# Late additions of four experts straight into the output, in place of six experts' through a table and a merge

## The chip, the cores and the metric

One core of a Trainium2 chip runs the whole program in one launch. The metric is the device time of one execution in microseconds (us), the median over the runs. The profile is of one further execution; its times count from the start of its span.

## The reference, cut to what matters

A network of four parts is computed on 2048 tokens of 512 numbers. The first three (a quantised projection added to x, a gated block with weights from a table of 16 values, a state space scan) give x, and the fourth is a mixture of 32 experts, 8 chosen per token:

```
probs = softmax(xn @ gate_w); w, sel = top_k(probs, 8)      # xn: layer norm of x
w = w / sum(w)
# rows are gathered by expert, at most C of them for each expert
g = xg @ w_gate;  u = xg @ w_up                              # per expert
y = (silu(g) * u) @ w_down
out = zeros.at[t_slot].add(w_slot * y)                       # back to the tokens, summed
x = x + out
```

Sizes of the fourth part: 32 experts, hidden size 512, inner size 192.

## The kernel before, in words

The first stage (`front_block`) forms weights, the quantised part and the inputs of the scan. Its ScalarE also fills tables in memory with zeros, one DMA in every ninth slot of its order (`FILLS_AT`). The second stage (`mix_and_experts_block`) runs the gated block and the scan over four batches. Then come the experts, one after another, and the change lies there.

**Rows by expert.** GpSimd sends each token's normalised row eight times, by indirect DMA, into a table sorted by expert (`send`, L1581). An expert takes 576 rows of it, in five tiles: four of 128 rows and one of 64 (`NT`, `TILE_ROWS`). Expert e below 8 needs only the first e + 1 rounds of sending, so the experts start while GpSimd still sends.

**One expert.** SyncE's queue loads its weights (`load_raw`, L1436), its row tiles (`load_tile`, L1457) and the weights and token numbers of its rows (`load_meta`, L1445). TensorE transposes tiles (L1924), multiplies up (L1954) and down (L1977), each operand split into a high and a low part by ScalarE and VectorE. Its order is written out by hand: in the step of expert e it also transposes the tiles of expert e + 1 and makes the last three tiles down of expert e - 1. ScalarE scales each finished tile by its rows' weights into one of `YBUF` = 8 result buffers (`result`, L2203). A buffer is free again when what was done with it has landed.

**What becomes of a result.** While GpSimd still sends, ScalarE stores the results of the first `DEFER` = 6 experts back into the table of rows (`store`, L2212). From expert 6 on GpSimd adds each tile to the output by indirect DMA with addition (`add_result`, L1614). Two tiles of one expert never name the same token, but two experts may; so before an expert's five additions GpSimd waits until all earlier ones have landed (`all_out`).

**The stored results.** From expert 7 on SyncE's queue loads two stored tiles per expert (`load_late`, into `LATE` = 6 buffers), and GpSimd adds them behind the expert's own five to a second table, `late_sum`, which the first stage filled with zeros (`add_late`, L1625). The second table never meets the output's own additions, so these need no wait on them. After expert 22's additions (`MERGE`) everything has to land, and one DMA adds the whole table of 4 MB to the output (L1687); expert 23's additions wait for it.

**SyncE's waits.** `load_meta` of expert e waits until the additions of expert e - 4 have landed (L1285 is the line of the wait), and everything behind it in SyncE's queue waits with it.

Of the kernel before, what the change touches and what calls it, by code (L numbers as in the profile page):

```python
# [6 lines left out]
P = 128  # L7
F32 = mybir.dt.float32
# [4 lines left out]
ALU = mybir.AluOpType  # L13
# [3 lines left out]
NB, S, D = 4, 512, 512  # L17
# [54 lines left out]
def fill(eng, s, zero, i, n, filled):  # L72

    eng.dma_start(s["XG"][0:XROWS, :].rearrange("(p r) n -> p r n", p=P)[:, bass.ds(i, n), :],
                  zero[:, :].unsqueeze(1).to_broadcast([P, n, PITCH])).then_inc(filled, 16)
# [9 lines left out]
SLOTS = PAIRS * WHALVES  # L85
OH = 6
AHEAD = 4
FILLS_AT = range(4, 4 + 9 * 18, 9)
AHEAD_AT = 170
AHEAD_LOADS = 7  # L90
STATE_AT = 18560
# [68 lines left out]
def front_block(nc, d, s, filled, w_out, x1_out, ahead_in, ahead):  # L160

    with ExitStack() as ctx:
# [19 lines left out]
        e = sb("e_all", [P, DC, S], F32)  # L182
# [4 lines left out]
        zeros = sb("zeros", [P, PITCH], F32)  # L187
# [116 lines left out]
        def _(sp):  # L304
# [68 lines left out]
            for t in range(SLOTS + 8):  # L373
# [19 lines left out]
                    store_u(pb)  # L393
                if po == 0 and 0 < pb <= NB:
                    store_dt(pb - 1)
            sp.wait_ge(filled, 16 * (FILLS + 2))

        @block.gpsimd
        def _(pool):
# [185 lines left out]
        def _(act):  # L585
# [66 lines left out]
            def tasks_of_slot(t):  # L652
                if t % PAIRS == PAIRS - 1 and t < SLOTS:
                    evict(t // PAIRS)
                if t in FILLS_AT:
                    i = FILLS_AT.index(t)
                    if i > FILLS:
                        act.dma_start(s["LS"].rearrange("(p r) n -> p r n", p=P),
                                      zeros[:, 0:D].unsqueeze(1).to_broadcast([P, TILES, D])).then_inc(filled, 16)
                    else:  # L660
                        fill(act, s, zeros, i * FILL, FILL if i < FILLS else 1, filled)
                for m in range(DC):
                    if batch_at(t, TAP_AT[m]) >= 0:
                        first_tap(batch_at(t, TAP_AT[m]), m)
                    if batch_at(t, SILU_AT[m]) >= 0:
                        silu_of_conv(batch_at(t, SILU_AT[m]), m)
                if batch_at(t, LOW_AT + 1) >= 0:
                    low_rank(batch_at(t, LOW_AT + 1))
                for m in range(DC):
                    if batch_at(t, STEP_AT[m]) >= 0:  # L670
                        step_size(batch_at(t, STEP_AT[m]), m)
                for k in range(2):
                    if batch_at(t, EXP_AT[k]) >= 0:
                        exponent(batch_at(t, EXP_AT[k]), k)
                for k in range(2):
                    if batch_at(t, LN_AT[k]) >= 0:
                        logarithm(batch_at(t, LN_AT[k]), k)
# [246 lines left out]
TILES = NB * TT  # L924
# [3 lines left out]
FILL = 16  # L928
FILLS = XROWS // P // FILL
# [5 lines left out]
NT = -(-UNIT // P)  # L935
# [4 lines left out]
YBUF = 8  # L940
LATE = 6
MBUF = 4
DEFER = 6
META = 1 + E_N
LATE_PER = 2
AWAY = float(2 * XROWS)
EARLY = NB - 2
STAGED = 3
# [40 lines left out]
def mix_and_experts_block(nc, d, s, out, filled, w_out, x1_out, ahead_in, ahead):  # L989
# [4 lines left out]
    with ExitStack() as ctx:  # L994
        sems, over_sems = [], []

        def sem(name):
            sems.append(ctx.enter_context(nc.semaphore("late_" + name)))
            return sems[-1]
# [226 lines left out]
        y_stored = [sem(f"y_stored{q}") for q in range(YBUF)]  # L1226
        y_added = [sem(f"y_added{q}") for q in range(YBUF)]
        late_added = sem("late_added")
        merged = sem("merged")
        over_added = sem("over_added")  # L1230

        o_raw = over_sem("raw")
# [19 lines left out]
        out_rows = out.rearrange("b s n -> (b s) n")  # L1252
        xn_rows = s["XN"].rearrange("b s n -> (b s) n")
        LATE_TILES = NT * DEFER
        MERGE = DEFER + 1 + -(-LATE_TILES // LATE_PER)

        def wait_column(eng, k):

# [30 lines left out]

        def late_of_period(e):  # L1290

            k = e - DEFER - 1
            return range(max(0, LATE_PER * k), min(LATE_TILES, LATE_PER * (k + 1))) if k >= 0 else range(0)

        @block.sync
        def _(sp):
# [164 lines left out]
            def load_late(i):  # L1461
                q = i % LATE
                if i == 0:
                    all_out(sp, LATE_TILES)
                if i >= LATE:
                    sp.wait_ge(late_added, 16 * (i - LATE + 1))
                at, rows = row_of(i)
                sp.dma_start(yl[0:rows, q, :], s["XG"][at:at + rows, 0:D]).then_inc(late_in[q], 16)
                sp.dma_start(late_id[0:rows, q, :], s["XG"][at:at + rows, D:D + 2]).then_inc(late_in[q], 16)
# [14 lines left out]
            for e in range(E_N):  # L1484
                load_raw(e + 2)
                for j in range(NT):
                    load_tile(NT * (e + 1) + j + RING)
                for i in late_of_period(e):
                    load_late(i)
            sp.wait_ge(flag_ready, 1)  # L1490
            n = more_than_unit(sp)
# [19 lines left out]
                        sp.dma_start(over_meta[0:OVER_R, 2:4], w[:, 0:2]).then_inc(o_meta, 16)  # L1511
                need(sp, o_yout, E_N * OVER_T)
            sp.wait_ge(x3_out, 16 * NB)
            sp.wait_ge(filled, 16 * (FILLS + 2))
            all_out(sp, NT * E_N)
            sp.wait_ge(late_added, 16 * LATE_TILES)
            sp.wait_ge(merged, 16)

        @block.gpsimd
        def _(pool):  # L1520
# [63 lines left out]

            def send_waiting(w, first, end):
                if first == 0:
                    pool.wait_ge(filled, 16 * (FILLS + 2))
                    pool.wait_ge(waiting_in, 16 * w + 16)
                    pool.wait_ge(where_ready, w + 1)
                for j in range(first, end):  # L1590
                    k, n = divmod(j, STAGED)
                    send(w * STAGED + n, k, waiting[w][:, n, :])
# [26 lines left out]
            def add_late(i):  # L1619
                q = i % LATE  # L1620
                rows = TILE_ROWS[i % NT]
                if i > 0 and i % NT == 0:
                    pool.wait_ge(late_added, 16 * i)
                pool.wait_ge(late_in[q], 32 * (i // LATE) + 32)
                pool.indirect_dma_start(out=s["LS"],  # L1625
                                        out_offset=bass.IndirectOffsetOnAxis(ap=late_id[0:rows, q, 0:1].bitcast(U32), axis=0),
                                        in_=yl[0:rows, q, :], in_offset=None, bounds_check=NB * S - 1,
                                        oob_is_err=False, compute_op=ALU.add).then_inc(late_added, 16)
# [44 lines left out]
            for e in range(DEFER, E_N):  # L1673
                pool.wait_ge(meta_in[e % MBUF], 32 * (e // MBUF) + 32)
                if e > DEFER:
                    all_out(pool, NT * e)
                if e == MERGE + 1:
                    pool.wait_ge(merged, 16)
                for j in range(NT):
                    add_result(e, j)  # L1680
                for i in late_of_period(e):
                    add_late(i)
                    done = i + 1
                if e == MERGE:
                    pool.wait_ge(late_added, 16 * LATE_TILES)
                    all_out(pool, NT * e + NT)
                    pool.dma_start(out_rows.rearrange("(p r) n -> p (r n)", p=P), s["LS"].rearrange("(p r) n -> p (r n)", p=P),  # L1687
                                   accum_op=ALU.add, max_dma_last_dim=8192).then_inc(merged, 16)
            assert done == LATE_TILES
            pool.wait_ge(flag_ready, 1)  # L1690
            n = more_than_unit(pool)
# [1021 lines left out]
def build(nc, d, out, stage=None):  # L2713
# [7 lines left out]
        "X1": nc.dram_tensor("x1_store", [NB, S, D], F32).ap(),  # L2721
        "XN": nc.dram_tensor("xn_store", [NB, S, PITCH], F32).ap(),
        "XG": nc.dram_tensor("x_by_expert", [XROWS + P, PITCH], F32).ap(),
        "LS": nc.dram_tensor("late_sum", [NB * S, D], F32).ap(),
    }
    with ExitStack() as whole:

# [64 lines left out]
```

## Time and profile before

| what | value |
|---|---|
| median of 3 runs | 1835.95 us (1835.48 to 1837.2) |
| the profiled execution's own time | 1838.54 us |
| its span | 1836.8 us |
| TensorE busy | 1548.2 us (84%) |
| VectorE busy | 1312.9 us (71%) |
| ScalarE busy | 910.5 us (50%) |
| GpSimd busy | 798.9 us (43%) |
| additions to the output, L1614 | 130 of 1.60 us each |
| additions to the second table, L1625 | 30 of 2.13 us each |

A busy share is a mean over stages with different limits; what an edit is worth is read from its own stage. Busy time of GpSimd at an indirect DMA is that of issuing it; it lands later, without GpSimd. An idle time stands in brackets behind an instruction, with what ended it. The name given there is inferred, and where that engine had long been done it was another, often a DMA.

### The profile page before, as it was taken

The numbers are of one execution on the slowest core, as the hardware profiler recorded it, in microseconds if no ns is written. First come the engines' busy times: TensorE is split into PE (matmuls) and PEld (weight loads), VectorE is DVE, ScalarE is ACT, GpSimd is POOL, SyncE is SP. The second block draws the span as 40 slices with busy tenths as digits, with TensorE's granted clock in tenths as the row PEclk, the third lists the DMA queues.
The fourth block names the chain that finished last, engine by engine and source line by source line (L and its number), as shares of the span: only waits on it lengthen the run. The fifth ranks groups of instructions, "written<-read, shape, count | busy, mean of one in ns | idle before, by whom it ended". The sixth has DMA issues, their size and how long they took to land. (4 is left out here: it accounts for less than half of the span.)

```text
span 1836.8 us, 26417 instructions
## 1 busy us (share of the span) xinstructions
PE 1548.2 (84%) x9418; PEld 1317.3 (72%) x9426; DVE 1312.9 (71%) x1901; ACT 910.5 (50%) x1577; POOL 798.9 (43%) x485
## 2 busy tenths in 40 slices
PE   5866768678638986997799689978999999999896
PEld 4444455445438986896799679857888898989795
DVE  6776588775769989998999999744555555555452
ACT  3444544536344445344444534424666666665563
POOL 1010010010055456545679557556515676762545
PEclk9878878888769996998799789989999999999998
DMA  7988889986873491376169437759989999999876
GB/s 205 345 261 274 283 313 366 324 299 199 300 267 105 172 358 60 137 264 259 65 222 385 198 112 247 268 190 349 357 289 245 254 257 262 260 246 233 217 176 83
DMA packets 189014, 445.87 MB, mean 243 GB/s; under 512 B 42688, under 2 KB 44736, under 8 KB 178640
## 3 DMA queue, kind: packets, MB, share of 16 engines
q1 hardware_dynamic: 116112, 283.76, 46.0%
q0 software_dynamic: 31760, 74.48, 17.3%
q10 hardware_dynamic: 41008, 85.89, 13.0%
q8 instruction: 78, 1.28, 0.3%
q14 instruction: 56, 0.46, 0.1%
HBM read 246.97 MB, written 205.48 MB: 246 GB/s over the span
## 5 line engine op out<-in xcount | busy, mean ns | idle before, releaser
L1535 POOL TENSOR_TENSOR mix_st<-mix_Bb,mix_du 128x2048 f32<-128x2048 f32 x64 | 293.4, 4584 | 227.8 <-DVE mix_st L2398 208.3
L2390 DVE TENSOR_TENSOR_SCAN mix_st<-mix_YY,mix_st 128x512 f32<-128x512 f32 x256 | 311.8, 1218 | 35.0 <-ACT mix_YY L2055 34.7
L2055 ACT ACTIVATE mix_YY<-mix_dt,mix_A 128x512 f32<-128x512 f32 x256 | 177.0, 691 | 285.7 <-DVE mix_st L2390 285.4
L1614 POOL DMA_INDIRECT out_x<-moe_ys,moe_meta x130 | 207.8, 1599 | 198.1 <-ACT moe_ys L2203 120.1
L1747 PE MATMUL mix_G<-mix_xThi,mix_wup 128*128 128x256 f32 x1408 | 273.1, 291 | 16.9 <-issue 16.2
L1747 PEld LDWEIGHTS mix_G<-mix_xThi,mix_wup 128*128 128x128 f32 x1408 | 231.7, 199 | 19.7 <-issue 18.1
L1954 PE MATMUL mix_Dp<-moe_xhi,moe_whi 128*128 128x288 f32 x768 | 233.0, 303 | 1.5 <-ACT moe_xhi L2166 1.5
L1954 PE MATMUL mix_Dp<-moe_xlo,moe_whi 128*128 128x288 f32 x768 | 227.3, 296 | 0.0
L1954 PE MATMUL mix_Dp<-moe_xhi,moe_wlo 128*128 128x288 f32 x768 | 227.2, 296 | 0.0
L458 PE MATMUL front_L<-front_oh,front_pick 128*128 128x512 f32 x528 | 178.1, 475 | 45.2 <-ACT front_wst L605 28.8
L1773 PE MATMUL mix_YY<-mix_ident,mix_st 128*128 128x128 f32 x1024 | 148.7, 301 | 69.7 <-DVE mix_st L2398 69.7
L1747 PE MATMUL mix_G<-mix_xTlo,mix_wup 128*128 128x256 f32 x704 | 203.8, 289 | 0.0
L2540 DVE TENSOR_TENSOR moe_xlo<-mix_G,moe_xhi 128x512 fp32r<-128x512 f32 (+1 forms) x160 | 102.0, 638 | 139.2 <-ACT moe_xhi L2166 136.3
L1773 PEld LDWEIGHTS mix_YY<-mix_ident,mix_st 128*128 128x128 f32 x1024 | 129.1, 155 | 81.2 <-DVE mix_st L2398 44.7
L765 DVE TENSOR_SCALAR front_oh<-front_idx,front_kcol 128x1536 fp32r<-128x1536 int32 x176 | 176.6, 1048 | 13.9 <-PE front_L L458 10.3
L458 PEld LDWEIGHTS front_L<-front_oh,front_pick 128*128 128x128 f32 x528 | 110.0, 221 | 95.4 <-DVE front_oh L765 41.4
L2398 DVE TENSOR_TENSOR mix_st<-mix_st,mix_Cb 128x1024 f32<-128x1024 f32 x128 | 165.7, 1295 | 0.9
L1954 PEld LDWEIGHTS mix_Dp<-moe_xhi,moe_whi 128*128 128x128 f32 x768 | 145.2, 189 | 7.0 <-ACT moe_xhi L2166 1.8
L1954 PEld LDWEIGHTS mix_Dp<-moe_xlo,moe_whi 128*128 128x128 f32 x768 | 145.5, 189 | 2.3
L2530 DVE TENSOR_TENSOR moe_wlo<-moe_raw,moe_whi 128x768 fp32r<-128x768 f32 (+1 forms) x96 | 100.2, 1046 | 63.8 <-ACT moe_whi L2155 63.8
L1954 PEld LDWEIGHTS mix_Dp<-moe_xhi,moe_wlo 128*128 128x128 f32 x768 | 145.1, 189 | 0.0
L1747 PEld LDWEIGHTS mix_G<-mix_xTlo,mix_wup 128*128 128x128 f32 x704 | 140.1, 199 | 1.4
(260 smaller groups left out, 3057.8 us busy)
## 6 DMA issues: line engine op xcount, KB each, us to landing
x_by_expert<-front_zeros ACTq DMA_DIRECT2D x16, 4480.0 KB, 24.5
mix_wup<-w_halves SPq DMA_DIRECT2D x44, 1024.0 KB, 5.6
moe_raw<-in_ew SPq DMA_DIRECT2D x32, 1280.0 KB, 8.1
moe_xt<-x_by_expert SPq DMA_DIRECT2D x128, 256.0 KB, 7.8
mix_wdn<-w_halves SPq DMA_DIRECT2D x44, 512.0 KB, 7.1
front_idx<-in_idx SPq DMA_DIRECT2D x44, 384.0 KB, 9.1
w_halves<-front_wst SPq DMA_DIRECT2D x44, 384.0 KB, 8.1
mix_Bb<-bc_rows SPq DMA_DIRECT2D x16, 1024.0 KB, 10.5
```

The source lines that it names most:

```text
L458: last = nc.tensor.matmul(L[:, n, :], pick[:, j, :, :].rearrange("p a n -> p (a n)"), oh[:, t % OH, n * S:(n + 1) * S], start=(j == 0), st ...
L765: nc.vector.tensor_scalar(oh[:, t % OH, :], idx[:, h % 2, :], kcol[:, j:j + 1], None, ALU.is_equal).then_inc(onehot_made, 1)
L1535: nc.gpsimd.tensor_tensor(st[:, g % STBUF, :, :], Bb[:, q, :, :], du[:, k % 2, :].unsqueeze(1).to_broadcast([P, NG, S]), ALU.mult).then_in ...
L1614: pool.indirect_dma_start(out=out_rows, out_offset=bass.IndirectOffsetOnAxis(ap=meta[0:rows, e % MBUF, j, 0:1].bitcast(U32), axis=0), in_= ...
L1747: last = nc.tensor.matmul(G[:, i % 2, v, :], wup[:, j % UPBUF, part, v * D + c * P:v * D + (c + 1) * P], x[:, c, cols], start=(n == 0), st ...
L1773: last = nc.tensor.matmul(Y[:, t, :], st[:, g % STBUF, n, t * P:(t + 1) * P], ident[:, :], is_transpose=True, start=(q == 0 and n == 0 and ...
L1954: last = nc.tensor.matmul(Dp[:, m % 4, 0:HALF_U], w[:, e % 2, at:at + P], x[:, e % 2, c, cols], start=(n == 0), stop=(n == len(steps) - 1))
L2055: nc.scalar.activation(dA, dt[:, k % 2, :], ACT.Exp, scale=A[:, c, m:m + 1]).then_inc(da_ready, 1)
L2390: nc.vector.tensor_tensor_scan(r, dA, r, 0.0, ALU.mult, ALU.add).then_inc(scanned, 1)
L2398: nc.vector.tensor_tensor(r, r, Cb[:, l % GROUPS, own, :], ALU.mult).then_inc(prod_ready, 1)
L2530: nc.vector.tensor_tensor(wlo[:, e % 2, part[c]], raw[:, e % 2, part[c]], whi[:, e % 2, part[c]].bitcast(F32), ALU.subtract).then_inc(wlo_ ...
L2540: nc.vector.tensor_tensor(xlo[:, e % 2, :, at], T[:, n % 2, :].rearrange("p (c t) -> p c t", c=DC)[:, :, 0:rows], xhi[:, e % 2, :, at].bit ...
```

## The change

The results of the first four experts are put off, not of six. A put-off expert's five tiles are added together, straight into the output: behind the additions of experts 6, 9, 12 and 15, once these have landed. The next expert's additions wait until the late ones have landed. The second table, its fill and the merge are gone. SyncE's queue loads the stored tiles one step earlier, and its waits for free buffers count whole experts.

```diff
-FILLS_AT = range(4, 4 + 9 * 18, 9)
+FILLS_AT = range(4, 4 + 9 * 17, 9)
...
-                    if i > FILLS:
-                        act.dma_start(s["LS"].rearrange("(p r) n -> p r n", p=P),
-                                      zeros[:, 0:D].unsqueeze(1).to_broadcast([P, TILES, D])).then_inc(filled, 16)
-                    else:
-                        fill(act, s, zeros, i * FILL, FILL if i < FILLS else 1, filled)
+                    fill(act, s, zeros, i * FILL, FILL if i < FILLS else 1, filled)
...
-DEFER = 6
+DEFER = 4
 META = 1 + E_N
-LATE_PER = 2
...
         def late_of_period(e):
 
-            k = e - DEFER - 1
-            return range(max(0, LATE_PER * k), min(LATE_TILES, LATE_PER * (k + 1))) if k >= 0 else range(0)
+            i, rest = divmod(e - DEFER - 2, 3)
+            return range(NT * i, NT * i + NT) if rest == 0 and 0 <= i < DEFER else range(0)
...
                 if i >= LATE:
-                    sp.wait_ge(late_added, 16 * (i - LATE + 1))
+                    sp.wait_ge(late_added, 16 * NT * ((i - LATE) // NT + 1))
...
-                for i in late_of_period(e):
+                for i in late_of_period(e + 1):
                     load_late(i)
...
             def add_late(i):
                 q = i % LATE
                 rows = TILE_ROWS[i % NT]
-                if i > 0 and i % NT == 0:
-                    pool.wait_ge(late_added, 16 * i)
                 pool.wait_ge(late_in[q], 32 * (i // LATE) + 32)
-                pool.indirect_dma_start(out=s["LS"],
+                pool.indirect_dma_start(out=out_rows,
...
                 if e > DEFER:
                     all_out(pool, NT * e)
-                if e == MERGE + 1:
-                    pool.wait_ge(merged, 16)
+                pool.wait_ge(late_added, 16 * done)
                 for j in range(NT):
                     add_result(e, j)
+                if late_of_period(e):
+                    all_out(pool, NT * e + NT)
                 for i in late_of_period(e):
                     add_late(i)
                     done = i + 1
-                if e == MERGE:
-                    pool.wait_ge(late_added, 16 * LATE_TILES)
-                    all_out(pool, NT * e + NT)
-                    pool.dma_start(out_rows.rearrange("(p r) n -> p (r n)", p=P), s["LS"].rearrange("(p r) n -> p (r n)", p=P),
-                                   accum_op=ALU.add, max_dma_last_dim=8192).then_inc(merged, 16)
```

The counts that follow from it change too: the waits on `filled` by one DMA, the semaphore `merged`, the constant `MERGE` and the table itself are gone.

## Rows read from the trace of the kernel before

**Rows 1.** The head of the page.

```profile
span 1836.8 us, 26417 instructions
```

**Rows 2.** Windows: length, busy us of PE, PEld, DVE, ACT, POOL, clock, DMA, GB/s.

```profile
1600.00:1650.00 50.00, 50.00 (x340) 45.41 (x339) 27.56 (x47) 31.22 (x60) 33.74 (x21) 1.00 1.03 259
...
1690.00:1710.00 20.00, 15.15 (x97) 13.30 (x96) 4.92 (x9) 6.44 (x14) 7.68 (x5) 0.91 1.02 258
...
1750.00:1770.00 20.00, 20.00 (x138) 18.33 (x137) 10.87 (x19) 11.87 (x24) 10.16 (x7) 1.00 0.83 213
```

**Rows 3.** GpSimd's time line: expert 6's first and fifth, expert 7's first addition.

```profile
1372.33 1.78 POOL L1614 DMA_INDIRECT out_x<-moe_ys,moe_meta  x1 [37.32 <-ACT moe_ys L2203]
...
1383.83 1.85 POOL L1614 DMA_INDIRECT out_x<-moe_ys,moe_meta  x1 [0.30 <-issue]
1390.50 1.55 POOL L1614 DMA_INDIRECT out_x<-moe_ys,moe_meta  x1 [4.82 <-ACT moe_ys L2203]
```

**Rows 4.** GpSimd's time line around experts 20 and 21, two late additions between.

```profile
1614.61 1.80 POOL L1625 DMA_INDIRECT late_sum<-moe_yl,moe_late_id  x1 [0.30 <-issue]
1620.83 1.56 POOL L1625 DMA_INDIRECT late_sum<-moe_yl,moe_late_id  x1 [4.41 <-DMA late_sum<-moe_yl,moe_late_id]
...
1630.12 1.78 POOL L1614 DMA_INDIRECT out_x<-moe_ys,moe_meta  x1 [0.30 <-issue]
...
1637.31 1.54 POOL L1614 DMA_INDIRECT out_x<-moe_ys,moe_meta  x1 [0.30 <-issue]
```

**Rows 5.** GpSimd's time line: the merge, then first additions of experts, and the last.

```profile
1671.28 1.13 POOL L1687 DMA_DIRECT2D out_x<-late_sum  x1 [4.21 <-issue]
1699.65 1.62 POOL L1614 DMA_INDIRECT out_x<-moe_ys,moe_meta  x1 [27.23 <-DMA out_x<-late_sum]
...
1713.55 2.12 POOL L1614 DMA_INDIRECT out_x<-moe_ys,moe_meta  x1 [5.01 <-ACT moe_ys L2203]
...
1730.90 2.58 POOL L1614 DMA_INDIRECT out_x<-moe_ys,moe_meta  x1 [7.92 <-issue]
...
1749.71 1.56 POOL L1614 DMA_INDIRECT out_x<-moe_ys,moe_meta  x1 [8.92 <-ACT moe_ys L2203]
...
1784.13 2.42 POOL L1614 DMA_INDIRECT out_x<-moe_ys,moe_meta  x1 [8.08 <-ACT moe_ys L2203]
...
1822.71 1.56 POOL L1614 DMA_INDIRECT out_x<-moe_ys,moe_meta  x1 [3.96 <-issue]
...
1830.15 1.43 POOL L1614 DMA_INDIRECT out_x<-moe_ys,moe_meta  x1 [0.30 <-issue]
```

**Rows 6.** ScalarE's time line: first tiles of experts 22, 23, 25; 24's fourth, 31's last.

```profile
1652.16 0.67 ACT L2203 ACTIVATE moe_ys<-mix_YY,moe_meta 128x512 f32<-128x512 f32 x1
...
1669.75 0.67 ACT L2203 ACTIVATE moe_ys<-mix_YY,moe_meta 128x512 f32<-128x512 f32 x1
...
1707.31 0.69 ACT L2203 ACTIVATE moe_ys<-mix_YY,moe_meta 128x512 f32<-128x512 f32 x1 [10.57 <-DMA out_x<-moe_ys,moe_meta]
...
1712.49 0.68 ACT L2203 ACTIVATE moe_ys<-mix_YY,moe_meta 128x512 f32<-128x512 f32 x1
...
1820.72 0.68 ACT L2203 ACTIVATE moe_ys<-mix_YY,moe_meta 64x512 f32<-64x512 f32 x1 [0.46 <-PE mix_YY L1977]
```

**Rows 7.** TensorE's time line at its hole.

```profile
1708.14 0.77 PE L1977 MATMUL mix_YY<-moe_whi,moe_ahi 128*128 128x512 f32 x1 [4.85 <-ACT moe_ys L2203]
```

**Rows 8.** Waits of SyncE's queue, 1370 to 1837: us in total, times, longest.

```profile
SPq L1285 <- DMA out_x<-moe_ys,moe_meta: 107.7, 14, 45.0
```

**Rows 9.** Loads of expert weights from 1300 on: ns, first and last start.

```profile
L1436 SPq DMA_DIRECT2D moe_raw<-in_ew x27: 327/328/666, 1309.4 to 1768.2; - x27
```

**Rows 10.** The fill of the second table, and the second stage's first load.

```profile
L658 ACTq DMA_DIRECT2D late_sum<-front_zeros x1: 617/617/617, 468.7 to 468.7; - x1
...
DMA to landing us min/median/max: 24.1/24.1/24.1
...
515.00 0.35 SPq L1373 DMA_DIRECT2D mix_A<-in_alog  x1
```

More of the change, by code:

```diff
@@ L395, in _ @@
                     store_dt(pb - 1)
-            sp.wait_ge(filled, 16 * (FILLS + 2))
+            sp.wait_ge(filled, 16 * (FILLS + 1))
         @block.gpsimd
@@ L1228, in mix_and_experts_block @@
         late_added = sem("late_added")
-        merged = sem("merged")
         over_added = sem("over_added")
@@ L1254, in mix_and_experts_block @@
         LATE_TILES = NT * DEFER
-        MERGE = DEFER + 1 + -(-LATE_TILES // LATE_PER)
         def wait_column(eng, k):
@@ L1513, in _ @@
             sp.wait_ge(x3_out, 16 * NB)
-            sp.wait_ge(filled, 16 * (FILLS + 2))
+            sp.wait_ge(filled, 16 * (FILLS + 1))
             all_out(sp, NT * E_N)
             sp.wait_ge(late_added, 16 * LATE_TILES)
-            sp.wait_ge(merged, 16)
         @block.gpsimd
@@ L1586, in send_waiting @@
                 if first == 0:
-                    pool.wait_ge(filled, 16 * (FILLS + 2))
+                    pool.wait_ge(filled, 16 * (FILLS + 1))
                     pool.wait_ge(waiting_in, 16 * w + 16)
@@ L2723, in build @@
         "XG": nc.dram_tensor("x_by_expert", [XROWS + P, PITCH], F32).ap(),
-        "LS": nc.dram_tensor("late_sum", [NB * S, D], F32).ap(),
     }
```

## The prediction

> **What bounds the kernel now.** I read four views in this order: the page's head, the windows of the expert stage, the time lines of GpSimd, ScalarE and TensorE there, and the waits of the DMA queues. The span is 1836.8 us [rows 1]. In the expert stage TensorE has work without a gap: 50.00 of 50 us between 1600 and 1650, and 20.00 of 20 between 1750 and 1770 [rows 2]. Expert 22's first tile is scaled at 1652.16 and expert 23's at 1669.75 [rows 6], so one expert takes 17.59 us; I call this the period. The one hole is between 1690 and 1710: TensorE 15.15 of 20 us, its granted clock 0.91 [rows 2]. The reader should follow this hole back. TensorE waits 4.85 us for ScalarE [rows 7]; ScalarE's result at 1707.31 waited 10.57 us for an addition to the output to land, since it needs a free one of the eight result buffers [rows 6]; that addition, expert 23's first, went out at 1699.65 after 27.23 us of waiting for the merge, which was issued at 1671.28 [rows 5]. Expert 25's first tile is scaled at 1712.49; two periods after 1669.75 would be 1704.93 [rows 6]. So the merge costs TensorE 7.56 us.
>
> The second thing to see is what GpSimd does before and after it. A train is the five additions of one expert; no train may start until the one before it has landed. Before the merge two late additions stand between trains: expert 20's fifth addition goes out at 1630.12, expert 21's first at 1637.31 after only 0.30 us of idle [rows 4]. The late ones fill the landing time, which they can because they go to another table. After the merge GpSimd is behind and runs train after train: expert 24's starts at 1713.55, expert 28's at 1784.13, four cycles of 17.65 us on average (the longest 18.81, from 1730.90 to 1749.71) [rows 5]. A cycle is some 7.4 us of issuing (1822.71 to 1830.15, the last train) and 10 us of landing. The last load of weights goes out at 1768.2 [rows 9]; the three cycles from 1784.13 to 1822.71 take only 12.86 each [rows 5]. So a cycle beside loads takes as long as a period, and GpSimd, once behind, stays behind: it gained nothing on TensorE in these four.
>
> **The change, part by part.** The table's fill is 4096 KB, lands 24.1 us after 468.7, and the next stage's first load goes out at 515.00 [rows 10]: 22 us of other work of the first stage hide its end. Zero; without that cover it could give at most its 24.1 us. Five stores each of experts 4 and 5 leave ScalarE's queue, and ten late tiles with their two loads each leave SyncE's; TensorE is full there, so zero. Their ten additions go to GpSimd, which now waits 37.32 us before its first addition at 1372.33 [rows 3]; two trains of some 7.4 us of issue, even with 10 of landing, fit. Zero; if they didn't, they would start the lag below earlier. On SyncE the loads of row weights for experts 8 and 9 now wait for these additions, as later ones do already.
>
> The merge goes: gain 7.56 us at TensorE. A second gain is possible at the end: the last addition goes out at 1830.15, in a train that had to wait for the one before [rows 5]. Its tile is scaled at 1820.72 [rows 6]; 1.6 later is 1822.3, so with no lag up to 7.8 us less. I estimate 6, since the issue of expert 31's five additions takes 7.44 and its last tiles come close together. It comes only if the lag is gone by expert 28. Together, 13.4 us bounds the gain.
>
> Now the cost. After the trains of experts 6, 9, 12 and 15 GpSimd waits until the train has landed, issues five late additions, and must see them land before the next expert's train. Nothing runs in either landing. So each is one more cycle, four in all, and what is queued behind is the next train, whose landing frees result buffers for ScalarE and so TensorE's banks. Its price is bounded from below by 7.44 of issue plus 6.22 (a late addition at 1614.61 to the one that waited for it at 1620.83 [rows 4]), 13.66 us, and from above by the longest cycle, 18.81 [rows 5]. I take 17.65: the same five additions at the same distance from the loads.
>
> *First one, expert 6.* Its fifth addition goes out at 1383.83 and the next train starts at 1390.50 [rows 3], now 17.65 later: 1408.2. On time is 1669.75 less 16 periods, plus the 1.6 us between scaling and addition (expert 6's 1372.33 against 1669.75 less 17 periods), so 1389.9; the lag is 18.
>
> *What a lag costs.* The merge gave a lag of 1699.65 - 1671.3 = 28.4, and TensorE lost 7.56. Afterwards the lag is 1713.55 against 1694.9 (1687.34 + 7.56, the delayed schedule of expert 24) plus 1.6: 17, and TensorE is full at it [rows 2]. So about 18 to 20 us are free, and what goes beyond is lost. The first late train costs nothing.
>
> *Does it close before expert 9?* By 17.65 against 17.59 it does not. *Experts 9, 12 and 15* then each add a cycle to a lag of 17 to 18. TensorE must lose it, less one relief: weights and tiles are loaded once per expert, so for each additional train one cycle of GpSimd runs without loads and takes 12.86, not 17.65. Loss 17.65 - 4.79 = 12.9 each, 38.6 together. At expert 28 the lag is as before, so the end is too: zero there. Sum: 38.6 - 7.56 = +31.0.
>
> *The same from GpSimd's side.* From 1390.50 to expert 28's train there are 25 trains (experts 7 to 27, four late). With 22 beside loads and 3 without: 22 x 17.65 + 3 x 12.86 = 426.9, so 1817.4 and not 1784.13: +33.3. I take +32: span 1868.8.
>
> *SyncE's queue.* Its loads for the experts four ahead wait for a train's landing: in all 107.7 us in 14 waits, one of 45.0 [rows 8], and TensorE's only hole is explained without them. The late tiles' loads now wait for whole late trains, with the next raw weights and tiles queued behind them. If such a load falls into the cycle that should be relieved, the 4.79 are not saved: 3 x 4.79 = 14 more, the upper bound, 1882.
>
> The Trainium skill, DMA: Bandwidth & Descriptors, "Anatomy of one DMA — SWDGE (gpsimd) path", gives 2.0 us plus bytes over 436 KB per us for one such transfer. That would land a 64-row addition in an estimated 2.3 us, a late train would cost under 10, every lag would be gone before the next late train, and the change would gain the whole 13.4. The trace disagrees: 12.86 us per cycle even without loads leave over 5 for landing [rows 5]. The sum does not use the page.
>
> **The rivals.** *The lag closes (faster).* If the loads fall between the additions and a cycle behind takes 7.44 + 6.7 (1383.83 to 1390.50, a train on time beside loads [rows 3]) = 14.1, GpSimd catches up 3.5 per period. The lags after the four late trains would then be 15, 18, 22 and 24; the excess over 20 costs 6 us, and all is closed by expert 23. Then -7.56 + 6 - 6 = -7.6: 1828. It decides below a cycle of about 14.9, where losses of 13 meet the gains. For it speaks that landing; against it that all four cycles beside loads took 17 or more. The page's rule is the far end of this rival, 1822.
>
> *It closes in part.* A cycle of 15.9, midway between 14.1 and 17.65, gives lags after the late trains of 16, 27, 31 and 31. The excess over 20, less a relief of 15.9 - 12.86 = 3 each, is 4, 8 and 8; the lowered clock adds some 2 each (the merge cost 7.56 for 4.85 of idle), and the lag is gone at the end: 26 - 7.56 - 6 = +12: 1848.
>
> *GpSimd sets the pace throughout.* All 25 cycles beside loads: 25 x 17.65 = 441, +47.6: 1884. For it, that the late tiles' loads come on top; against it, that a waiting TensorE asks for no loads.
>
> **How the numbers follow.** The profiled run took 1838.54, 1.74 more than its span; the median of the runs shown, 1835.95, is 2.6 below that, and I put the difference on the median: 1835.95 + 32 = 1868. Chances: the forecast with its own range (22 cycles at the 17.2 of the last two beside loads and 3 light ones give +23, no relief gives +46: 1859 to 1882) 0.58; GpSimd's pace throughout 0.07; closing in part 0.13 (1840 to 1858); closing entirely 0.17; the remaining 0.05 lie within 0.2% (3.7 us, about what a measurement tells from no change). So faster 0.17, same 0.05, slower 0.78. The range leaves out the faster case and a little above: 1836 to 1884.
>
> **What would show it.** Right: GpSimd's additions of expert 7 start near 1408, and at all four late trains the next expert's first addition is some 35 us after the one before, elsewhere 17 to 18; TensorE idle three times, some 10 us each, at experts 11, 14 and 17, each time for ScalarE's result, with the clock down after it; no hole near 1700; the last additions in trains as now. Wrong if first additions are 14 us apart after expert 7, if TensorE is full from 1372 on, or if the holes follow SyncE's loads and not result buffers.

## The result, and the profile after

| kernel | median | runs | ratio to before, 95% interval |
|---|---|---|---|
| before, beside it | 1836.58 us | 4 | |
| changed | 1869.82 us (1863.72 to 1871.42) | 4 | 1.0177 [1.0161, 1.0193] |

The change costs 33.2 us; 32 were forecast. The span of the profiled execution is 1868.2 us, against 1836.8 [rows 1] and 1868.8 in the forecast.

The windows of the changed kernel show where it went (length, busy us of PE, PEld, DVE, ACT, POOL, clock, DMA, GB/s):

```profile
span 1868.2 us, 26411 instructions
...
1450.00:1500.00 50.00, 41.48 (x243) 36.31 (x242) 19.47 (x33) 22.89 (x45) 23.91 (x15) 0.86 0.84 200
1600.00:1650.00 50.00, 39.14 (x233) 34.32 (x232) 19.33 (x33) 22.88 (x44) 23.08 (x15) 0.83 0.78 176
1690.00:1710.00 20.00, 20.00 (x131) 17.96 (x130) 10.91 (x19) 12.96 (x25) 9.65 (x6) 1.00 0.76 181
```

The one hole of before, between 1690 and 1710 [rows 2], is gone: 20.00 of 20. In its place TensorE has only 41.48 of 50 us from 1450 on and 39.14 from 1600 on, where before it had 50.00 in both (from 1600 on [rows 2]), and its clock is down there. TensorE's time line names what it waited for, at its three gaps (two of them in two parts):

```profile
1477.97 0.76 PE L1963 MATMUL mix_YY<-moe_whi,moe_ahi 128*128 128x512 f32 x1 [5.41 <-ACT moe_ys L2189]
1482.97 0.76 PE L1963 MATMUL mix_YY<-moe_whi,moe_ahi 128*128 128x512 f32 x1 [2.52 <-ACT moe_ys L2189]
...
1543.10 0.76 PE L1963 MATMUL mix_YY<-moe_whi,moe_ahi 128*128 128x512 f32 x1 [4.00 <-ACT moe_ys L2189]
1547.85 0.76 PE L1963 MATMUL mix_YY<-moe_whi,moe_ahi 128*128 128x512 f32 x1 [2.28 <-ACT moe_ys L2189]
...
1614.93 0.77 PE L1963 MATMUL mix_YY<-moe_whi,moe_ahi 128*128 128x512 f32 x1 [10.27 <-ACT moe_ys L2189]
```

It is ScalarE each time, and ScalarE's own time line says why: its result before the third gap waited 15.97 us for an addition to land, as the one at the merge had in the kernel before [rows 6].

```profile
1614.10 0.69 ACT L2189 ACTIVATE moe_ys<-mix_YY,moe_meta 128x512 f32<-128x512 f32 x1 [15.97 <-DMA out_x<-moe_ys,moe_meta]
```

GpSimd's time line has the cause. L1606 is an addition of the running expert, L1615 a late one. These are the first late train (behind expert 6) and the second (behind expert 9), each between two trains of the running experts, then expert 28's first and the last addition:

```profile
1373.53 1.55 POOL L1606 DMA_INDIRECT out_x<-moe_ys,moe_meta  x1 [7.52 <-issue]
...
1386.84 1.89 POOL L1615 DMA_INDIRECT out_x<-moe_yl,moe_late_id  x1 [3.24 <-DMA out_x<-moe_ys,moe_meta]
...
1401.75 1.67 POOL L1606 DMA_INDIRECT out_x<-moe_ys,moe_meta  x1 [5.73 <-DMA out_x<-moe_yl,moe_late_id]
...
1439.20 2.27 POOL L1606 DMA_INDIRECT out_x<-moe_ys,moe_meta  x1 [9.91 <-issue]
...
1456.73 2.35 POOL L1615 DMA_INDIRECT out_x<-moe_yl,moe_late_id  x1 [7.96 <-DMA out_x<-moe_ys,moe_meta]
...
1471.09 1.54 POOL L1606 DMA_INDIRECT out_x<-moe_ys,moe_meta  x1 [4.71 <-DMA out_x<-moe_yl,moe_late_id]
...
1813.99 1.55 POOL L1606 DMA_INDIRECT out_x<-moe_ys,moe_meta  x1 [8.52 <-issue]
...
1860.86 1.43 POOL L1606 DMA_INDIRECT out_x<-moe_ys,moe_meta  x1 [0.31 <-issue]
```

From expert 6's first addition to expert 7's it is 28.2 us, from 9's to 10's 31.9; the other two late trains make 31.0 and 38.7. Elsewhere a cycle takes one period on average: from expert 18 (1638.32) to expert 28 (1813.99) ten cycles of 17.57.

For all that follows I use the lag as in the prediction: an expert's first addition less its first tile's scaling and 1.6 us. In the changed kernel it is 13.9 at expert 7, 16.2 at expert 9, 30.5, 28.5 and 37.4 behind the other three late trains, 17.0, 18.2 and 16.4 behind the holes, and 14.8 at expert 28. ScalarE's first tiles say what TensorE lost: from expert 4's (1333.51) to expert 31's (1847.61) 514.1 us, and without loss 26 periods and a last one of 14.87, 472.1: a loss of 42.0. By holes: 13.8, 12.1 and 16.1.

### The profile page after: what moved, and what is told of

Same layout as the page of the kernel before. It is cut to its first block and busy times, and to the rows that moved or that the text cites. A ratio compares the mean times of both kernels' runs of the same rounds, so it can differ in the third digit from the quotient of the medians.

```text
span 1868.2 us, 26411 instructions
## 1 busy us (share of the span) xinstructions
PE 1554.9 (83%) x9418; PEld 1321.1 (71%) x9426; DVE 1312.4 (70%) x1901; ACT 909.2 (49%) x1577; POOL 785.0 (42%) x484
## 5 line engine op out<-in xcount | busy, mean ns | idle before, releaser
L1606 POOL DMA_INDIRECT out_x<-moe_ys,moe_meta x140 | 224.3, 1602 | 236.7 <-issue 139.1
L1733 PE MATMUL mix_G<-mix_xThi,mix_wup 128*128 128x256 f32 x1408 | 273.0, 291 | 17.1 <-issue 16.2
L761 DVE TENSOR_SCALAR front_oh<-front_idx,front_kcol 128x1536 fp32r<-128x1536 int32 x176 | 176.5, 1048 | 14.5 <-PE front_L L458 10.3
L2189 ACT ACTIVATE moe_ys<-mix_YY,moe_meta 128x512 f32<-128x512 f32 (+1 forms) x160 | 109.2, 683 | 90.0 <-DMA out_x<-moe_ys,moe_meta 63.8
```

What stands on the lines that cost most here:

```text
L761: nc.vector.tensor_scalar(oh[:, t % OH, :], idx[:, h % 2, :], kcol[:, j:j + 1], None, ALU.is_equal).then_inc(onehot_made, 1)
L1606: pool.indirect_dma_start(out=out_rows, out_offset=bass.IndirectOffsetOnAxis(ap=meta[0:rows, e % MBUF, j, 0:1].bitcast(U32), axis=0), in_= ...
L1733: last = nc.tensor.matmul(G[:, i % 2, v, :], wup[:, j % UPBUF, part, v * D + c * P:v * D + (c + 1) * P], x[:, c, cols], start=(n == 0), st ...
L2189: nc.scalar.activation(ys[0:rows, n % YBUF, :], YY[0:rows, n % 2, :], ACT.Copy, scale=meta[0:rows, e % MBUF, j, 1 + e:2 + e]).then_inc(ys_ ...
```

## The experiments

**What a second table without waits does.** `own_table_no_waits` is the changed kernel with its late trains pointed at another table, which is not merged, and both waits on landing gone (a late train waits only for the late train before it).

```diff
-                pool.indirect_dma_start(out=out_rows,
+                pool.indirect_dma_start(out=s["LS"],
...
-                pool.wait_ge(late_added, 16 * done)
                 for j in range(NT):
                     add_result(e, j)
-                if late_of_period(e):
-                    all_out(pool, NT * e + NT)
```

> The late additions stay where the changed kernel has them, five behind experts 6, 9, 12 and 15, but go to a second table of zeros, so that neither landing is waited for; the table is not merged, so the output lacks the first four experts' share. If the two landing waits of a late train are what costs: five additions of 1.85 us, of which the landing of the train before covers 5 to 7, leave a lag of 3 to 5 us that closes before the next; no hole at TensorE, first additions 17 to 18 us apart, 1823 to 1832 us. If SyncE's loads behind the late tiles cost, or the number of additions and their traffic: as the changed kernel, 1860 or more.

Measured: 1824.62 us, 0.9929 [0.9913, 0.9946], 11.6 under before. GpSimd's time line at the second late train (L1621):

```profile
1437.66 1.93 POOL L1621 DMA_INDIRECT late_sum<-moe_yl,moe_late_id  x1 [0.30 <-issue]
...
1448.22 1.66 POOL L1610 DMA_INDIRECT out_x<-moe_ys,moe_meta  x1 [0.30 <-issue]
...
1464.03 1.55 POOL L1610 DMA_INDIRECT out_x<-moe_ys,moe_meta  x1 [6.88 <-issue]
...
1479.75 1.55 POOL L1610 DMA_INDIRECT out_x<-moe_ys,moe_meta  x1 [6.82 <-issue]
```

The late train fills the landing of expert 9's train and takes only its issue. The lag is 6.6 at all four experts that follow a late train, and it closes: 6.6, 4.8, 3.0 here, cycles of 15.8 and 15.7. Of TensorE its windows show 250.00 of 250 us busy from 1372 to 1622. The late work itself, 20 additions and their loads, costs TensorE nothing here.

`own_table_waits` has the second table, too, but keeps both waits.

> As the kernel before this one, late additions into a second table that is not merged (the output lacks the first four experts' share), but with both waits of the changed kernel kept. If the waits cost and not what is added to: 1864 to 1875 us, three holes at TensorE near experts 11, 14 and 17. If adding to the same rows of the output twice in close order is what is slow: below 1855.

Measured: 1870.7 us, 1.0181 [1.0164, 1.0198], as the changed kernel. The holes are back, the second with gaps of 6.25 and 3.75, the third with one of 9.43:

```profile
1542.36 0.77 PE L1967 MATMUL mix_YY<-moe_whi,moe_ahi 128*128 128x512 f32 x1 [6.25 <-ACT moe_ys L2193]
1548.58 0.77 PE L1967 MATMUL mix_YY<-moe_whi,moe_ahi 128*128 128x512 f32 x1 [3.75 <-ACT moe_ys L2193]
1613.23 0.77 PE L1967 MATMUL mix_YY<-moe_whi,moe_ahi 128*128 128x512 f32 x1 [9.43 <-ACT moe_ys L2193]
```

So it is not that late and running additions meet in the same rows of the output. The two kernels differ by the waits of a late train alone and are 46 us apart: it is the order, one train at a time.

**Does a lag close if it is given time?** `every_sixth` puts the late trains behind experts 6, 12, 18 and 24.

```diff
-            i, rest = divmod(e - DEFER - 2, 3)
+            i, rest = divmod(e - DEFER - 2, 6)
```

> The changed kernel with its late trains behind experts 6, 12, 18 and 24, twice as far apart. If a cycle beside loads is as long as a period, so that a lag never closes: three holes of the same size three to nine experts later, 1863 to 1874 us. If the lag closes by 1.5 us or more per period: the three further periods take 4.5 or more off each of three losses, 1856 or less.

Measured: 1865.72 us, 1.0159 [1.0134, 1.0183]. The lag is 14.1 at expert 7 and 14.5 at expert 12: five cycles took nothing off it. The second late train then makes 30.2, and TensorE loses time at experts 15, 21 and 27 (25.1, 30.1 and 30.6 us for one period).

`one_late` keeps the first late train and drops the other three.

```diff
-            return range(NT * i, NT * i + NT) if rest == 0 and 0 <= i < DEFER else range(0)
+            return range(NT * i, NT * i + NT) if rest == 0 and i == 0 else range(0)
```

> The changed kernel with expert 0's late train alone; the shares of experts 1 to 3 are left out of the output. If the first late train is free at TensorE because a lag of up to about 20 us costs nothing: no hole, but the lag of 14 to 17 stays to the end and costs its 6 us there, 1827 to 1832. If each of the four costs a like part of the 47 us between 1870 and 1823 (the time with nothing late): 1835 or more, and a hole near expert 8.

Measured: 1825.3 us (9 runs, 1821.66 to 1834.36), 0.9948 [0.9932, 0.9965], a little under the range expected. The lag is 14.0 at expert 7 and 14.3 at expert 28, and stays between 13.4 and 16.3 between them. The first additions of experts 7 and 28:

```profile
1402.95 1.55 POOL L1607 DMA_INDIRECT out_x<-moe_ys,moe_meta  x1 [5.85 <-DMA out_x<-moe_yl,moe_late_id]
...
1772.60 1.56 POOL L1607 DMA_INDIRECT out_x<-moe_ys,moe_meta  x1 [8.02 <-issue]
```

That is 369.65 us for 21 cycles, 17.60 each: the period, though TensorE never waits for GpSimd here. A lag of 14 to 16 costs TensorE nothing, and it does not close. Why a train that is free to run faster keeps TensorE's pace for 370 us was the open question.

**Is it the loads?** `no_weight_loads` is the changed kernel with only 8 of the 2560 weight columns loaded from expert 2 on.

```diff
-                    sp.dma_start(raw[:, e % 2, :], d["ew"][e]).then_inc(raw_in[e % 2], 16)
+                    n = RW if e < 2 else 8
+                    sp.dma_start(raw[:, e % 2, 0:n], d["ew"][e][:, 0:n]).then_inc(raw_in[e % 2], 16)
```

> The changed kernel, but from expert 2 on only 8 of 2560 columns of each expert's weights are loaded (the products use what the buffers held before, so the output is wrong in all experts after the second); everything else, the row tiles' loads too, stays. If the loads beside the additions are what makes a cycle as long as a period: cycles behind schedule of 13.5 to 15.5 us, lags that close by 2 to 4 per period between late trains, no or one small hole, 1824 to 1845 us. If a cycle's length is GpSimd's and the additions' own: 17 to 18 us as before and 1865 or more.

Measured: 1816.39 us, 0.9895 [0.9872, 0.9918], below all that was expected. First additions of experts 7, 8 and 9:

```profile
1394.47 1.55 POOL L1607 DMA_INDIRECT out_x<-moe_ys,moe_meta  x1 [4.90 <-DMA out_x<-moe_yl,moe_late_id]
...
1408.48 1.54 POOL L1607 DMA_INDIRECT out_x<-moe_ys,moe_meta  x1 [5.06 <-ACT moe_ys L2190]
...
1422.58 1.55 POOL L1607 DMA_INDIRECT out_x<-moe_ys,moe_meta  x1 [3.43 <-issue]
```

Cycles of 14.0 and 14.1 behind schedule; the lag falls from 13.1 to 6.0 before the next late train, is 21.2 behind the fourth, and is gone by expert 21. TensorE has no hole. So the lag stays because of the weight loads.

**Through SyncE's waits?** In `one_late` SyncE's queue waits 42 times for additions to land, in its loads of row weights. So its loads are released by the end of a train and go out beside the next; a lag could hold itself up in this way. `ten_buffers` had been a first try at SyncE: ten late buffers, so that its late loads need not wait for a late train just sent.

```diff
-LATE = 6
+LATE = 10
...
-                sp.dma_start(yl[0:rows, q, :], s["XG"][at:at + rows, 0:D]).then_inc(late_in[q], 16)
+                sp.dma_start(yl[0:rows, q, :], s["XG"][at:at + rows, 0:D]).then_inc(late_in[i // NT % 2], 16)
```

> The changed kernel with ten buffers for late tiles in place of six, so that SyncE's queue never waits for a late train that has just been issued (in the changed kernel it does so three times, 25.5 us in all, with weights and row tiles queued behind). If GpSimd's landing waits set the time: within 6 us of the changed kernel, 1862 to 1872, the three holes stay. If the loads held up in SyncE's queue are what TensorE misses: 1850 or less and smaller holes.

Measured: 1874.93 us, 1.0213 [1.0184, 1.0242], some 3 us above the range of the first expectation. The late loads' wait fell from 25.5 us to 1.4, and the holes stayed. The other wait of SyncE, for row weights, was still there, 294.0 us in 42 times. So `one_late_meta5` gives the row weights a fifth buffer:

```diff
-MBUF = 4
+MBUF = 5
```

> As one_late (one late train only, the shares of experts 1 to 3 left out), with a fifth buffer for row weights, so that SyncE's loads for expert e wait for the additions of expert e - 5 and not e - 4. Theory (the lag holds itself: SyncE's loads are released by the landing of a train and so go out beside the next one): no such wait is left at a lag of 14, cycles of 14 to 16 us, the lag falls from 14 by some 3 per expert and is gone by expert 12; time 1819 to 1826. Rival (loads slow the landing wherever they stand): cycles 17 to 18, lag 13 to 16 to expert 28 as before; time as one_late, 1825.

Measured: 1822.64 us, 0.9933 [0.9917, 0.9948]. The waits of SyncE's queue between 1400 and 1770 (total us, times, longest), first `one_late`, then with the fifth buffer:

```profile
SPq L1279 <- DMA out_x<-moe_ys,moe_meta: 168.6, 42, 8.9
SPq L1451 <- PE mix_G L1911: 95.5, 63, 1.7
SPq L1429 <- DVE moe_wlo L2517: 23.0, 18, 2.9
```

```profile
SPq L1428 <- DVE moe_wlo L2517: 115.7, 21, 5.6
SPq L1451 <- PE mix_G L1911: 110.4, 83, 1.7
SPq L1429 <- DVE moe_wlo L2517: 59.8, 21, 2.9
```

No wait for an addition is left, the loads now go by TensorE's and VectorE's schedule alone, and the lag is still 14.1 at expert 7 and 15.6 at expert 28, with cycles of 16.3 to 18.7. The time lies in the theory's range, but the lag doesn't do what the theory says, and so the theory fell: the lag doesn't hold itself up through SyncE. Its rival, that the loads slow the landing wherever they stand, gave nearly the right cycles (17 to 18), but doesn't say why a lag of 6.6 closes beside the same loads in `own_table_no_waits`.

A look into one cycle of `one_late_meta5` says more. SyncE's weight load, then GpSimd's five additions and the next train's first:

```profile
1666.72 0.33 SPq L1430 DMA_DIRECT2D moe_raw<-in_ew  x1
```

```profile
1662.83 1.55 POOL L1607 DMA_INDIRECT out_x<-moe_ys,moe_meta  x1 [6.89 <-issue]
1664.69 1.55 POOL L1607 DMA_INDIRECT out_x<-moe_ys,moe_meta  x1 [0.30 <-issue]
1666.55 1.55 POOL L1607 DMA_INDIRECT out_x<-moe_ys,moe_meta  x1 [0.30 <-issue]
1668.41 1.55 POOL L1607 DMA_INDIRECT out_x<-moe_ys,moe_meta  x1 [0.30 <-issue]
1670.26 1.43 POOL L1607 DMA_INDIRECT out_x<-moe_ys,moe_meta  x1 [0.30 <-DMA out_x<-moe_ys,moe_meta]
1680.41 1.54 POOL L1607 DMA_INDIRECT out_x<-moe_ys,moe_meta  x1 [8.72 <-issue]
```

By the view of their line in short windows, the first of these five landed after 4.6 us and the last after 9.2:

```profile
DMA to landing us min/median/max: 4.6/4.6/4.6
...
DMA to landing us min/median/max: 9.2/9.2/9.2
```

The load of 1280 KB goes out in the middle of the train, 3.54 us before its last addition, and the last addition's landing holds the next train for 8.72 us. In the cycle with a lag of 6.6 of `own_table_no_waits` the load goes out 14.6 us before the last addition; that one landed in 7.3, and the next train was held for 6.88:

```profile
1441.12 0.33 SPq L1433 DMA_DIRECT2D moe_raw<-in_ew  x1
```

```profile
1455.73 1.42 POOL L1610 DMA_INDIRECT out_x<-moe_ys,moe_meta  x1 [0.30 <-issue]
```

So where in the period a train stands decides how fast its end lands. All cycles of `one_late_meta5` say the same: of the additions of experts 7 to 27, the 43 issued less than 4 us behind a weight load landed in 8.2 to 11.8 us, the 22 issued 12 to 16 us behind one in 4.5 to 5.4. In `no_weight_loads`, which loads the row tiles as before, 19 additions less than 4 us behind the load of 8 columns landed in 3.7 to 7.7. To see it whole, I took every cycle from expert 6 to expert 28 without a late addition or a piece of merge in it and with a period of TensorE within 0.16 of 17.59, from the traces of all kernels of this study and both compared (128 cycles of 13 kernels with weight loads, 18 of the one without). The table gives the mean cycle in us by the lag at its start, in brackets the number of cycles and the range:

```
lag at start   with weight loads            without
below 2        17.7  (12; as TensorE goes)  17.6 (7)
2 to 8         14.2  (16; 12.2 to 15.8)     13.8 (2)
8 to 13.5      18.3   (9; 17.2 to 19.7)     14.1 (4)
13.5 to 14.5   18.0  (33)                   -
14.5 to 15.5   17.5  (30)                   14.0 (2)
15.5 to 18     17.1  (14)                   12.9 (1)
18 and more    14.3  (14; 11.9 to 16.9)     13.3 (2)
```

A lag of 2 to 8 shrinks by some 3.4 us per period, one above 18 by 3.3, but one of 8 to 14.5 grows. So a train that was pushed beyond about 8 us runs into the weight load and is held at 14 to 15, in step with the loads. That this is by the load of weights, and not by the tile loads next to it, is shown by the last column, of one run. Where the edge lies is known less well: between 6.6, where a lag still closed, and 11.5 there is a single cycle, of `eight_pieces_meta5`, which took 17.8 us from a lag of 8.2.

**What SyncE's wait does cost.** `after_meta5` is the changed kernel with the fifth buffer and nothing else.

> The changed kernel with a fifth buffer for row weights and nothing else. Theory (the lag holds itself through SyncE's wait): lags fall between late trains by some 3 per expert; after the four late trains 14, 20 to 23, 24 to 28, 26 to 30; loss of TensorE 10 to 25 in place of 42; time 1836 to 1852. Rival (loads slow the landing wherever they stand): three holes of some 14 us as in the changed kernel, 1866 to 1872.

Measured: 1855.99 us, 1.0117 [1.0101, 1.0133]: between the two expectations. Three holes, but smaller ones; TensorE loses 28.0 and not 42.0. The largest gaps of the second and third:

```profile
1532.43 0.70 PE L1963 MATMUL mix_YY<-moe_whi,moe_ahi 128*128 128x512 f32 x1 [4.26 <-ACT moe_ys L2189]
1538.81 0.77 PE L1963 MATMUL mix_YY<-moe_whi,moe_ahi 128*128 128x512 f32 x1 [3.97 <-ACT moe_ys L2189]
...
1600.33 0.76 PE L1963 MATMUL mix_YY<-moe_whi,moe_ahi 128*128 128x512 f32 x1 [5.75 <-ACT moe_ys L2189]
```

From the train before a late one to the train after it takes 27.9, 29.5, 29.3 and 35.7 us in place of 28.2, 31.9, 31.0 and 38.7. The lag stays between late trains, as everywhere (14.6 at expert 7, 14.9 at expert 9). So some 13 of the 33 us (20.4 over before in place of 33.2) go with the wait of SyncE's row weights for additions: these loads, and those queued behind them, then go out later, into the very trains that are to catch up. That last half-sentence is argued; the runs show the 13 us. Nor do all 13 belong to the late trains: the fifth buffer gives the kernel before 3.5 us, too (`before_meta5`, below), and with it in both kernels the change costs 23.9 us.

**Versions in between.** `four_pieces` and `eight_pieces` are the kernel before with four experts put off and the merge cut up: four DMAs of 1 MB behind experts 15, 19, 23 and 27, or eight of 512 KB behind every second expert from 15 to 29.

```diff
+        PIECE = NB * S // 8
+        PIECES_AT = range(15, 31, 2)
...
-                if e == MERGE:
+                if e in PIECES_AT:
...
+                    own = slice(PIECE * PIECES_AT.index(e), PIECE * PIECES_AT.index(e) + PIECE)
+                    pool.dma_start(out_rows[own, :].rearrange("(p r) n -> p (r n)", p=P),
```

> The kernel before with four experts put off in place of six and its merge in four DMAs of 1 MB, behind experts 15, 19, 23 and 27. A piece holds GpSimd for 8 to 10 us in place of 28. If such a lag closes within four periods, as the 6.6 us behind the late additions to a table of their own did in two: no hole at TensorE, 1823 to 1828 us. If it sticks, as the lag of 15 us behind one late train did for 21 experts: the lags add up to 30 and the last pieces cost, 1830 to 1838.

> The same with eight DMAs of 512 KB behind every second expert from 15 to 29. A piece holds GpSimd for 5 to 7 us. If lags of that size close by 2.5 per period: 1824 to 1829 us without a hole. If they add up because two periods are too few: lags above 20 by expert 25 and 1830 to 1838.

Measured: 1846.49 us, 1.0064 [1.0042, 1.0086], beyond both expectations, and 1826.98 us, 0.9987 [0.9951, 1.0022]. A piece of 1 MB lands in 8.8 us (median) and leaves a lag of 11.5, beyond the 8 that close; it grows to 15.6 in three periods, the next piece makes 25.2, and TensorE loses a few us behind each piece from the second on. A piece of 512 KB lands in 5.5 us and leaves a lag of 4.2 to 6.8, which closes before the next one; TensorE has no hole. But the ten executions of `eight_pieces` fall into two lots, seven from 1824.24 to 1827.10, as expected, and three from 1844.77 to 1848.90, above both expectations. `eight_pieces_meta5` was to show whether SyncE's wait makes the second lot.

```diff
-MBUF = 4
+MBUF = 5
...
-                    sp.wait_ge(late_added, 16 * (i - LATE + 1))
+                    sp.wait_ge(late_added, 16 * NT * ((i - LATE) // NT + 1))
```

> Eight pieces of the merge with a fifth buffer for row weights (for want of a semaphore the pieces count on that of the late additions, and SyncE's wait for a free late buffer counts whole experts). Theory (the three executions of 1845 to 1849 were ones in which a lag held itself): all executions 1822 to 1828. Rival (they have another cause): again some near 1845.

Measured: 1837.24 us, 0.9998 [0.9977, 1.0018], two executions at 1822.17 and 1826.50 and nine from 1833.10 to 1841.59. With SyncE's wait for row weights all but out of the way most executions are slow all the same, so that wait alone doesn't make them so. The profiled execution is one of the nine, and shows the moment, behind the third and fourth piece (L1689):

```profile
1614.89 0.84 POOL L1689 DMA_DIRECT2D out_x<-late_sum  x1 [3.30 <-DMA out_x<-moe_ys,moe_meta]
1624.11 1.60 POOL L1615 DMA_INDIRECT out_x<-moe_ys,moe_meta  x1 [8.37 <-issue]
...
1641.87 1.70 POOL L1615 DMA_INDIRECT out_x<-moe_ys,moe_meta  x1 [7.71 <-DMA out_x<-moe_ys,moe_meta]
...
1659.04 0.86 POOL L1689 DMA_DIRECT2D out_x<-late_sum  x1 [7.28 <-DMA out_x<-moe_ys,moe_meta]
1667.60 1.93 POOL L1615 DMA_INDIRECT out_x<-moe_ys,moe_meta  x1 [7.70 <-DMA out_x<-late_sum]
```

This piece held the next train a little longer, 8.37 us, and left a lag of 8.2. The next cycle, 1624.11 to 1641.87, took 17.8 and closed nothing; the next piece made 16.6 of it, and at the end expert 31's train is 13.8 late. In this trace, then, a lag slips over the edge of the table above and stays. That this is also what parts the two lots of `eight_pieces` is not shown: its trace is of one of the seven.

Last, `before_meta5`, the kernel before with the fifth buffer and the same two changes of semaphores.

> The kernel before with a fifth buffer for row weights (and the same two changes of semaphores as eight_pieces_meta5). Theory (the lag holds itself): the merge still costs TensorE 5 to 8 us, but behind it cycles of 14 to 15 us, lag of 17 gone by expert 29, last additions 0 to 3 us earlier; time 1831 to 1836. Rival: cycles 17 to 18 to expert 28 as before; 1835 to 1837.

Measured: 1832.07 us (10 runs, 1830.37 to 1837.63), 0.9981 [0.9971, 0.9991], in the theory's range, but not by the theory: behind the merge the lag goes 28.3, 26.4, 15.2 and then stays at 13 to expert 28. It is 13 and not 17, and at the end 4.0 and not 5.7. This is the one version with all experts' shares in its output whose interval lies below 1: 3.5 us under before.

## Why the prediction was right

**The mechanism** was the one forecast: each late train stands between two landings, the lag grows, it exceeds what eight result buffers cover, and ScalarE and TensorE wait. The two tables without a merge show it, 46 us apart by the waits alone. Three holes for ScalarE's result, at experts 11, 14 and 17, no hole near 1700, and the last additions in trains again, all came. The sign "some 35 us" from one train to the next at a late train came out as 28.2, 31.9, 31.0 and 38.7.

**The first late train.** Forecast 17.65; measured 14.9 (1386.84 to 1401.75). It also began 3.7 us sooner, at 1386.84 and not at 1390.50. So expert 7's additions began at 1401.75 and not at 1408.2, with a lag of 13.9 and not 18. It was free, as said. The bounds 13.66 to 18.81 held it; the value taken was too high, since four cycles at a lag of 17 were taken to price a train at another place in the period.

**What lag is free.** 18 to 20 was read out of the merge; 16.2 cost nothing here, and behind the holes 16.4 to 18.2 remained. That is near enough for the sum, but a lag that stays at 17 to 18 is not quite free: in `own_table_waits` TensorE lost 8.2 us over the ten periods from expert 18 on, at lags of 16.3 to 18.7, and in `ten_buffers` 5.0 over the eight from expert 20 on, at 15.8 to 18.2, with no late train there.

**That the lag doesn't close.** Right, and the step on which all hung. But its reason, a cycle beside loads takes 17.65, is not a property of loads: beside the same loads a lag of 6.6 closes in `own_table_no_waits`, and one over 18 shrinks, too. The four cycles of [rows 5] began at lags of 24.6, 16.8, 17.8 and 17.3; three of them stood where cycle and period are nearly equal, and their mean was taken for all lags. The rival "the lag closes", a cycle of 14.1, had the right cycle for lags below 8; late trains with waits never leave one so small.

**Three losses.** Forecast 12.9 each, 38.6; measured 13.8, 12.1 and 16.1, 42.0. The relief of 4.79 stood in other places: not in the train behind (16.3 and 16.9 us behind the second and third late train), but these late trains themselves took only 14.4 each from their first addition to the next train. The fourth took 19.8, the train behind it 12.3. So the sum held; that each loss had the make-up I gave it, did not.

**The merge and the tail.** TensorE lost 7.7 between experts 6 and 31 before, and expert 6's first tile came 2.1 us sooner in the changed kernel (1368.68, against 1370.77). 42.0 - 7.7 - 2.1 = 32.2 later at expert 31, and the span is 31.4 longer. The 13.4 that bounded the gain came out as 11.6 in `own_table_no_waits`. Of the 6 us for a lag at the end I find less: from expert 31's first scaling to the end of the span it is 21.4 us before and 17.3 without any lag (`no_weight_loads`), 4.1 between them. And `one_late`, with its lag of 14, ends 17.8 behind, since the last three cycles, without loads, bring 14.3 down to 4.0.

**SyncE.** It was a rival for 14 us on top of the sum. Its wait was worth 13 us by the fifth buffer (9 with that buffer in both kernels), but they are part of the 33 measured and no addition to them. The sum gave this wait no term of its own, and without it the sum of 32 would have been too high. And at the second and third late train a price that was 3.2 us too high stood against a relief of 4.79 that hardly came. So the mechanism was right, but that the total came within 2 us of the forecast is in part luck.

**The skill's rule.** The Trainium skill, DMA: Bandwidth & Descriptors, "Anatomy of one DMA — SWDGE (gpsimd) path", would land an addition of 64 rows in an estimated 2.3 us. In the changed kernel the landing of the additions of L1606, of 64 and 128 rows, is 3.7, 9.4 and 12.0 us (least, median, most); the trace disagrees, as that of the kernel before did.

## What to carry to other kernels

Work that waits for nothing can fill another transfer's landing; the same work with a wait ahead of it and one behind costs a landing of its own, each time. Price a chain of issue and landing at the place in the period where it will stand, beside which loads, and not by its mean: a delay may close below one size and be held in step with the loads above it. A sum that comes out right is no proof of its terms: test them one by one. When a merge is cut into pieces, cut until what one piece leaves closes before the next, with room to spare.

## What was not expected of the hardware

- An addition's landing depends on where the weight load stands: 4.6 us for the first of a train, 9.2 for the last, issued 3.5 us behind a load of 1280 KB.
- GpSimd's trains kept TensorE's period to 0.01 us over 21 cycles in `one_late`, 17.60 against 17.59, with TensorE full throughout; with the fifth buffer, where SyncE's loads wait for no addition either, it is 17.66 over the same 21. What ties them is the load of weights.
- Behind the gap of 10.27 us TensorE's granted clock was 0.50, the level of 1.2 GHz, from 1615 to 1621, and 0.92 on average in the 20 us after. One period there took 13.54 us too long, the gap being 10.27 of it.

These are the windows behind the last point:

```profile
1605.00:1615.00 10.00, 0.07 (x1) 0.10 (x1) 0.00 (x0) 0.90 (x2) 4.71 (x4) 0.61 0.42 54
1615.00:1621.00 6.00, 5.41 (x13) 3.64 (x14) 3.55 (x6) 4.67 (x10) 2.93 (x2) 0.50 0.72 96
1621.00:1641.00 20.00, 20.00 (x126) 18.29 (x125) 10.94 (x19) 11.91 (x23) 10.19 (x7) 0.92 0.79 197
```
